# Self-loops added piece by piece, and a block's end work one or two source tiles later

### Which function is being tuned?

```python
def gat_layer(x, src, dst, W, a_s, a_d, b, concat):
    h = (x @ W).reshape(N, H, C)
    alpha_s = jnp.einsum('nhc,hc->nh', h, a_s)
    alpha_d = jnp.einsum('nhc,hc->nh', h, a_d)
    logits = jax.nn.leaky_relu(alpha_s[src] + alpha_d[dst], 0.2)
    m = jax.ops.segment_max(logits, dst, num_segments=N)
    e = jnp.exp(logits - m[dst])
    s = jax.ops.segment_sum(e, dst, num_segments=N)
    a = e / s[dst]
    out = jax.ops.segment_sum(h[src] * a[:, :, None], dst, num_segments=N)
    out = out.reshape(N, H * C) if concat else out.mean(axis=1)
    return out + b
...
loops = jnp.arange(N)
src, dst = concatenate([src, loops]), concatenate([dst, loops])
h = gat_layer(x, src, dst, W1, as1, ad1, b1, concat=True)
out = gat_layer(h, src, dst, W2, as2, ad2, b2, concat=False)
x = _layernorm(x + out)
```

### Which lines change?

The self-loops of a block, four pieces of one source tile each, are added at tiles 12, 14, 16 and 18 of the subtraction loop, one piece at a time, instead of all at tile 20 (the fifth number is for blocks of five pieces, and there are none). The row sums go from tile 1 to 2, the copy of the sums from 2 to 3, the normalising from 3 to 4, the features from 4 to 5 and their copy from 7 to 9. The copies of the next block's destination rows go from tiles 12 and 15 to 13 and 16; the matmuls that make the rows stay at 10 and 13.

```diff
-        AT_AGG, AT_SUM, AT_NORM, AT_H, AT_HOUT, AT_AD, AT_AD_OUT, AT_LOOPS = 2, 1, 3, 4, 7, (10, 13), (12, 15), 20
+        AT_AGG, AT_SUM, AT_NORM, AT_H, AT_HOUT, AT_AD, AT_AD_OUT, AT_LOOPS = 3, 2, 4, 5, 9, (10, 13), (13, 16), (12, 14, 16, 18, 20)
...
-            def self_loops(bb):
+            def self_loops(bb, part=None):
                 b = bb % NBLK
-                pool.wait_ge(c_in[bb % NS3], 16 * (bb // NS3 + 1))
-                for hi in range(b * DB // P, min(NT, -(-(b + 1) * DB // P))):
+                his = range(b * DB // P, min(NT, -(-(b + 1) * DB // P)))
+                assert len(his) <= len(AT_LOOPS)
+                if not part:
+                    pool.wait_ge(c_in[bb % NS3], 16 * (bb // NS3 + 1))
+                for hi in his if part is None else his[part:part + 1]:
                     d0, d1 = max(b * DB, hi * P), min((b + 1) * DB, (hi + 1) * P)
                     cd = cblk[bb % NS3][:, (d0 - b * DB) // WIN:(d1 - b * DB) // WIN, hi, :]
                     last = g.tensor_tensor(cd, cd, by_win(ident[:, d0 - hi * P:d1 - hi * P]), ALU.add)
-                last.then_inc(loops_in, 1)
+                    if hi == his[-1]:
+                        last.then_inc(loops_in, 1)
...
-                        if hi == AT_LOOPS and bb + 2 < 2 * NBLK:
-                            self_loops(bb + 2)
+                        if hi in AT_LOOPS and bb + 2 < 2 * NBLK:
+                            self_loops(bb + 2, AT_LOOPS.index(hi))
```

### What does the profiler show before the change?

How to read it: one execution, slowest core, us unless ns; L and a number is a source line. 1 busy time by engine, 2 the same in 40 slices (tenths; PEclk the granted TensorE clock), 3 DMA queues, 4 the chain that set the end, 5 groups by cost and what they waited for, 6 DMA issues and landing times. The chain is left out here.

```text
span 2902.5 us, 49545 instructions
## 1 busy us (share of the span) xinstructions
PE 2017.5 (70%) x11559; PEld 1157.7 (40%) x11560; DVE 2147.8 (74%) x4538; ACT 1568.4 (54%) x2754; POOL 1740.7 (60%) x1309
## 2 busy tenths in 40 slices
PE   5466566658889988898789863666666736666666
PEld 3233333336666766676566651111111211111112
DVE  4544444438888888888888868888888488888884
ACT  1133333345555555554555524777878648777784
POOL 7588200007777777777777003777777547777774
PEclk6555555557676677667876766888888868888887
DMA  2355444434444444443444250111111101111000
GB/s 57 99 200 206 185 170 170 179 143 112 109 108 110 109 107 110 110 110 108 108 109 109 66 237 21 79 79 80 79 79 79 79 0 79 79 79 80 0 0 11
DMA packets 148480, 293.24 MB, mean 101 GB/s; under 512 B 35082, under 2 KB 112554, under 8 KB 139930
## 3 DMA queue, kind: packets, MB, share of 16 engines
q1 hardware_dynamic: 120250, 234.39, 22.3%
q0 software_dynamic: 28128, 57.66, 7.8%
HBM read 204.08 MB, written 87.86 MB: 101 GB/s over the span
## 5 line engine op out<-in xcount | busy, mean ns | idle before, releaser
L495 POOL DMA_INDIRECT edge_mem<-table,edge_mem x832 | 915.7, 1101 | 612.1 <-DVEq L901 339.3
L532 POOL TENSOR_TENSOR node_mem<-node_mem 128x896 f32<-128x896 f32 x350 | 727.3, 2089 | 216.3 <-ACT node_mem L625 151.6
L1060 DVE SCALAR_TENSOR_TENSOR node_mem<-ps,edge_mem 128x448 f32<-128x448 f32 x700 | 410.5, 616 | 154.4 <-ACT ps L634 137.0
L634 ACT ACTIVATE ps<-node_mem 128x448 f32<-128x448 f32 x700 | 434.8, 622 | 143.8 <-POOL node_mem L532 92.0
L625 ACT ACTIVATE node_mem<-node_mem 128x448 f32<-128x448 f32 x700 | 458.3, 656 | 0.0
L1035 DVE SCALAR_TENSOR_TENSOR ps<-edge_mem,node_mem,ps 128x448 f32<-128x448 f32 x672 | 414.9, 678 | 0.0
L1332 PE MATMUL ps<-node_mem 128*64 128x448 f32 x700 | 290.6, 674 | 177.9 <-DVE node_mem L1060 149.4
L1332 PE MATMUL ps<-node_mem,x 128*64 128x448 f32 x700 | 290.3, 683 | 171.8 <-DVE node_mem L1060 141.8
L1242 PE MATMUL ps<-edge_mem,node_mem 128*128 x2496 | 304.8, 224 | 89.8 <-PEq L1235 84.5
L1213 PE MATMUL ps<-node_mem 128*128 128x100 bf16 x1612 | 255.2, 273 | 156.9 <-issue 152.4
L564 ACT COPY edge_mem<-ps 128x400 f32<-128x400 f32 x416 | 169.9, 530 | 339.1 <-PE ps L1213 339.1
(11 more groups left out here) (223 smaller groups left out, 2506.8 us busy)
## 6 DMA issues: line engine op xcount, KB each, us to landing
c_dram<-edge_mem SPq DMA_DIRECT2D x52, 1600.0 KB, 5.3
edge_mem<-c_dram SPq DMA_DIRECT2D x14, 5600.0 KB, 16.0
node_mem<-attrs SPq DMA_DIRECT2D x836, 44.0 KB
node_mem<-ds_dram SPq DMA_DIRECT2D x104, 256.0 KB
edge_mem<-table,edge_mem POOLq DMA_INDIRECT x832
table<-edge_mem SPq DMA_DIRECT2D x5, 320.0 KB, 3.9
x<-x SPq DMA_DIRECT2D x1, 768.0 KB
out<-edge_mem SPq DMA_DIRECT2D x1, 768.0 KB
```

Source lines behind the costliest of these rows:

```text
L495: g.indirect_dma_start(ring[:, i % RING, :], None, table, bass.IndirectOffsetOnAxis(src_e[:, i:i + 1], 0)).then_inc(g_sem[q % 4], 16)
L532: g.tensor_tensor(t_s[:, k % 3, :, :], t_s[:, k % 3, :, :], n_s[:, bb % 2, :, :], ALU.subtract).then_inc(sub_done, 1)
L634: a.activation(e_ps(k)[:, h, :], t_s[:, k % 3, h, :], ACT.Exp, bias=as02[:, h, hi:hi + 1], scale=0.8).then_inc(exp_done, 1)
L1060: v.scalar_tensor_tensor(by_win(p_s[:, k % 2, h, :]), by_win(e_ps(k)[:, h, :]), BIG, cblk[bb % NS3][:, :, hi, :], ALU.min, ALU.mult).then_ ...
```

### How long did it take before?

| what | value |
|---|---|
| time, median of 3 | 2901.74 us (2901.7 to 2906.31) |
| profiled execution | 2904.3 us, span 2902.5 us |
| VectorE (DVE) busy | 2147.8 us (74%) |
| TensorE (PE) busy | 2017.5 us (70%) |
| GpSimd (POOL) busy | 1740.7 us (60%) |
| ScalarE (ACT) busy | 1568.4 us (54%) |
| GpSimd, the subtraction (L532) | 350 of 2089 ns |
| GpSimd, the self-loops (L508) | 56 in 21.9 us |
| VectorE, weighting (L1060) | 700 of 616 ns |
| VectorE, maximum steps (L1035) | 672 of 678 ns |
| VectorE, normalising multiply (L1067) | 14 in 24.1 us, mean 1724 ns |

### Did it help?

About level: a run takes 0.16% less time than it did.

The changed kernel takes 2899.14 us (median of 20 runs, 2895.15 to 2903.71) against 2902.44 us for the kernel before, also 20 runs. The ratio is 0.9984, 95% interval 0.9977 to 0.9990: 4.6 us faster by the ratio, 3.3 us by the medians. The profiled execution took 2900.8 us, its span is 2899.0 us; VectorE is busy for 2133.7 us (before 2147.8).

A forecast was written before the change was run, and what follows sets the result against it. VectorE was taken to set the pace for a block's first eighteen tiles, a serial chain after that; +24.6 us of waiting at tile 2, -15 at the normalising multiply and -2.8 at the row copies gave +6.8, forecast 2908.5 us, range 2896 to 2922.

The forecast's parts named there:

- the row copies: Attention stage, next block's destination rows: copying them later removes a ScalarE wait costing VectorE 0.23 us a block, 2.8 us.
- The strongest way to the other side: Block tail: ScalarE copies the maxima 0.8 us earlier, twelve times; with the multiply's gain about 2899 us; faster had chance 0.17.
- The stall: Start of a block, before VectorE's weighting of tile 2: a wait of about 2.05 us for TensorE, 24.6 us in twelve blocks.
- The multiply: VectorE's normalising, one tile later: no longer overlaps GpSimd's subtraction, 2.15 to 0.65 us in ten blocks, saving 15 us.
- The self-loops: Block tail on GpSimd, 1.55 us: spreading them takes nothing off the path, since GpSimd idled 3.00 us behind them for VectorE.
- The sum: Whole kernel: 24.6 - 15 - 2.8 = +6.8 us, so slightly slower; slower had chance 0.48.

### Why was the prediction wrong?

The prediction was 2908.5 us, slightly slower; the kernel became slightly faster, 2899.14 against 2902.44 us.

**The main cause of the outcome.** Two parts of the change work against each other. Copying the next block's destination rows one tile later, alone, took the kernel from 2903.92 to 2886.41 us. Copying a finished block's sums one tile later, alone, took it to 2915.37 us. Both together gave 2900.03 us, a ratio of 0.9984 to the kernel before, which is the ratio of the whole change, so beside them the rest adds nothing that can be seen. The whole change with only the copy of the sums put back took 2879.65 us.

**The step that failed: the row copies were valued at 2.8 us.** The prediction took the wait of 0.23 us that VectorE shows behind the second row copy in a regular block, times twelve. With the row copies alone moved the kernel gained 17.5 us. Its profiled execution is 16.5 us shorter than that of the kernel before, and ten of the fourteen blocks, those that have both the end work and the next block's maxima, give 13.1 us of this:
- 6.5 us in the stretch from a block's shift instruction to its tile 18. In a regular block it became 0.43 us shorter (58.84 to 58.41 or 58.40), not 0.23. In two of the ten blocks of the kernel before it was 0.9 and 1.5 us longer (59.75 and 60.34). In the longer one the granted clock was 0.50 at the second row: the row took 1.86 us instead of 1.02, ScalarE waited 2.70 us at its copy instead of 1.03, and VectorE's weighting then waited 1.35 us instead of 0.23. With the row copies a tile later rows of 1.86 us still came, but VectorE waited for none. The prediction priced every block as a regular one.
- 6.6 us in the tail, from tile 18 to the reduction of the maxima: 3.80 or 3.81 us in six of the ten blocks and 4.59 to 4.79 in four, where it had mostly been 4.88. The prediction's sum had no term for that.

**The strongest way to the other side was right in its mechanism, under a condition that it did not name.** It was that ScalarE, free of the row copies' waits, copies the maxima 0.8 us earlier and the whole tail starts that much sooner, in every block. With the row copies alone moved the copy did start 0.74 us earlier in nine of the ten blocks (0.12 instead of 0.86 us after the first weighting of tile 18). Where TensorE was at full clock, the tail became as much shorter: 3.80 or 3.81 us, against 4.54 at the same clock with the late copy. Where TensorE stayed at half clock, its turning of the maxima into columns took 1.96 us instead of 1.09 and ended last, and the early copy gained nothing: 4.89 us in the one tail with both, against 4.88. The full clock came in six of the ten tails with the row copies alone moved, and in two with the whole change. The time of about 2899 us that this way gave was met, but partly by luck: it counted on twelve tails of 0.8 us less, and the ten tails gave 4.0 us in all in the profiled executions (48.3 to 44.3), while the stretches up to tile 18 came out even (590.6 and 590.8 us).

**The stall was right.** VectorE was to wait about 2.05 us before the weighting of tile 2, because the accumulator is copied out four activations later; it waited 2.12 us.

**The multiply was right in size and wrong in its reason.** It was to fall from 2.15 us to about 0.65 in ten blocks, because one tile later GpSimd's subtraction is over; it fell to 0.63 in them (and rose from 0.69 to 1.75 in the last block of each layer). But moved alone the normalising brought it only to 1.55 us, and with the normalising left in place the late copy of the sums brought it to 0.62: it is VectorE's own stall that lets ScalarE and GpSimd finish first. So the stall's own price of 2.12 us a block comes with 1.52 us back at the multiply. With the copy of the sums put back in the changed kernel a block gained 1.28 us up to tile 18 (59.08 to 57.80), since the multiply then took 1.55 us; with the tails, which were shorter too, some 20 us in all. The Trainium skill ("SBUF — State Buffer", section "Who interferes with whom") says that VectorE and GpSimd share a pair of ports under an exclusive lock. The trace agrees in the main: the overlapping multiply ended 0.48 us after the subtraction, a little less than the 0.62 us that it takes alone.

**The self-loops were right.** Taken out of the tail they were to gain nothing, since GpSimd waited 3.00 us behind them for VectorE; in pieces alone the kernel took 2902.74 against 2903.92 us, ratio 0.9994 (0.9983 to 1.0006).

**The sum.** Stall and multiply, twelve and ten times, were put at +9.6 us, and the late copy of the sums alone measured +11.5. The sign was lost at the row copies: with the 17.5 us that they measured alone in place of 2.8 the sum is -7.9 us, where the change measured -3.3 by the medians.

**What stays open.** Why TensorE's clock is full in the tail of some blocks and half in others. Of the ten tails the full clock came in one in the kernel before, in six with the row copies or the normalising alone moved, in five with the self-loops alone, in six with all but the copy of the sums, and in one or two in each of the three kernels with the late copy of the sums. So it does not go with the row copies, and the late copy of the sums goes with few of them; but each count is from one execution, and no run changed only the clock.

### What carries over to other kernels?

Moving an in-order engine's copy to a later place, where its data is ready, can be worth far more than the wait that it shows on the bottleneck in a regular block. Look at the worst blocks too, where a producer on a lower clock makes the wait several times longer, and at what the engine does next: here the head of a serial chain started 0.74 us sooner. Where two chains meet, shortening one pays only as far as the other allows. A copy that frees an accumulator or a buffer should come as early as its data allow, because what waits for it is the next block's first work. When a change bundles several such moves, undo them one at a time: here one of them gave back what another gained.

### What did the runs show of the hardware that was not expected?

TensorE did not set the pace of the tiles, and yet its clock level moved the time. In one block of the kernel before, VectorE was busy throughout the four stretches of 2 us that lead into the tail, while TensorE was busy for 0.76, 1.50 and 1.06 us of three of them at a granted clock of 1.00 (2.4 GHz), then for 0.66 us of the fourth at 0.77, and the clock stood at 0.50 (1.2 GHz) from the next on; after three stretches in which TensorE was busy throughout it was at 1.00 again. At the lower level the eight column matmuls took 1.96 us instead of 1.09 and a tile's gather 2.29 instead of 1.50, and both lie on a chain of a block's tail. The full clock was worth 0.34 us a tail while ScalarE copied the maxima late (4.88 to 4.54), and 1.08 us where it copied them early (4.89 to 3.81).

The same multiply on VectorE took 2.15, 1.55 or 0.62 us, by where in GpSimd's 2.1 us subtraction it started: 0.40 us behind its start, 1.00 us behind, or after its end. It ended about half a microsecond after the subtraction in both cases of overlap.
